# Four first-norm powers in one instruction, a wait on a layer's rows at tile 20, and new places for the steps

**Trace summary.** How to read it: one execution, slowest core, us unless ns; L and a number is a source line. 1 busy time by engine, 2 the same in 40 slices (tenths; PEclk the granted TensorE clock), 3 DMA queues, 4 the chain that set the end, 5 groups by cost and what they waited for, 6 DMA issues and landing times.

```text
span 488.3 us, 17374 instructions; the slowest of 8 cores (482.9 to 488.3 us)
## 1 busy us (share of the span) xinstructions
PE 424.2 (87%) x6919; PEld 243.8 (50%) x6919; DVE 383.3 (78%) x1058; ACT 357.8 (73%) x989; POOL 221.9 (45%) x487
## 2 busy tenths in 40 slices
PE   6978998888998889998789998889998899979987
PEld 4623555523555523556424555434466344438876
DVE  5869985699984799885799875799974899985552
ACT  3679994599994599983699973699874799944341
POOL 4844566343565344565444465314475363551100
PEclk9989999999999999999999999999999999997999
DMA  4442500113000121000130000130021100000000
GB/s 92 140 132 65 194 9 12 27 26 82 3 15 9 26 61 45 3 18 9 28 84 18 3 19 11 27 97 3 3 85 34 26 15 3 3 1 2 1 11 12
DMA packets 26624, 17.78 MB, mean 36 GB/s; under 512 B 21784, under 2 KB 23204, under 8 KB 26160
## 3 DMA queue, kind: packets, MB, share of 16 engines
q1 hardware_dynamic: 26256, 16.61, 12.7%
q10 hardware_dynamic: 288, 0.07, 0.1%
HBM read 11.69 MB, written 0.26 MB: 24 GB/s over the span
## 4 chain that ended last, share of the span: by engine, by line
PE 25%; ACT 24%; DVE 21%; POOL 13%; issue 11%; DMA 3%; SPq 1%; ACTq 0%; POOLq 0%; DVEq 0%
ACT ex L907 21%; DVE negmax L661 13%; PE m L966 6%; POOL rstd L447 4%; PE mean L1098 2%; PE sc L1079 2%; PE sc L1137 2%; DMA row<-rows 2%; PE m L1137 2%; PE sc L1003 2%; DVE bn L601 1%; POOL rw L512 1%; PE m L1166 1%; PE sc L966 1%; POOL qf L483 1%
## 5 line engine op out<-in xcount | busy, mean ns | idle before, releaser
L907 ACT ACTIVATE ex<-sc,negmax 128x512 f32<-128x512 f32 x384 | 260.8, 727 | 19.3 <-DVE negmax L661 18.8
L661 DVE TENSOR_REDUCE negmax<-sc 128x1 f32<-128x512 f32 x384 | 244.6, 678 | 15.1 <-PE sc L1079 11.8
L1079 PE MATMUL sc<-kb,qb 96*32 96x512 bf16 x1536 | 137.0, 385 | 25.4 <-ACT ex L907 22.4
L1098 PE MATMUL mean<-ex,rw 128*32 128x512 f32 x768 | 101.2, 600 | 1.5 <-POOL rw L512 1.3
L1079 PEld LDWEIGHTS sc<-kb,qb 96*32 96x32 bf16 x1536 | 41.2, 95 | 106.6 <-ACT ex L907 88.0
L907 ACT ACTIVATION_READ_ACCUMULATOR ex<-sc,negmax 128x1 f32 x384 | 94.0, 245 | 0.0
L512 POOL TENSOR_TENSOR rw<-sel_sb,zinv 128x128 f32<-128x128 f32 x90 | 35.8, 398 | 122.7 <-DVE zinv L666 122.7
L447 POOL TENSOR_TENSOR rstd<-veps,nhalf 128x1 f32<-128x1 f32 x80 | 44.7, 560 | 82.0 <-DVE veps L610 81.6
L1021 PE MATMUL sc<-lay_sb 128*32 128x256 bf16 x460 | 27.1, 276 | 2.9 <-ACT ex L907 2.3
L859 ACT ACTIVATE kb<-m 96x512 bf16<-96x512 f32 x17 | 10.0, 590 | 26.0 <-PE m L1003 24.3
L1098 PEld LDWEIGHTS mean<-ex,rw 128*32 128x32 f32 x768 | 22.5, 110 | 11.9 <-POOL rw L512 4.2
(11 more groups left out here) (178 smaller groups left out, 709.1 us busy)
## 6 DMA issues: line engine op xcount, KB each, us to landing
qb<-qp SPq DMA_DIRECT2D x284, 16.0 KB
row<-rows SPq DMA_DIRECT2D x6, 448.0 KB, 6.1
fh_raw<-fh SPq DMA_DIRECT2D x2, 1024.0 KB, 6.1
w_sb<-w1t SPq DMA_DIRECT2D x6, 256.0 KB, 2.9
w_sb<-w2t SPq DMA_DIRECT2D x6, 256.0 KB, 3.7
g_sb<-gmat SPq DMA_DIRECT2D x1, 1024.0 KB, 7.2
wqk_sb<-wqk SPq DMA_DIRECT2D x1, 640.0 KB, 4.5
lay_sb<-lay SPq DMA_DIRECT2D x1, 576.0 KB, 5.8
```

Source lines behind the costliest of these rows:

```text
L661: nc.vector.tensor_reduce(negmax[:, s % RT:s % RT + 1], sc[s % NS][:, :], AX, ALU.max, negate=True).then_inc(max_ready, 1)
L907: nc.scalar.activation(ex[:, s % ET, :], sc[s % NS][:, :], ACT.Exp, bias=negmax[:, c:c + 1], accum_out=zsum[:, c:c + 1]).then_inc(exp_read ...
L1079: ins = nc.tensor.matmul(sc[s % NS][h * QS:h * QS + QS, :], qb[t % 2][:, h % 2, 2 * g + h // 2, q0:q0 + QS], kb[t % 2][:, 2 * g + h // 2, ...
L1098: ins = nc.tensor.matmul(mean[n * QS:(n + 1) * QS, :], rw[:, s % RT, :], ex[:, s % ET, :], start=(g == 0), stop=(g == NG - 1))
```

**Timings so far.**

| what | value |
| --- | --- |
| median of 3 runs | 490.65 us (489.92 to 490.83) |
| profiled execution, its own time | 490.11 us |
| its span, slowest core | 488.3 us (all cores 482.9 to 488.3) |
| busy: PE, VectorE (DVE), ScalarE (ACT), GpSimd (POOL) | 424.2, 383.3, 357.8, 221.9 us |
| chain that ended last, by engine | PE 25%, ACT 24%, DVE 21%, POOL 13%, issue 11% |
| chain that ended last, by line | exponential L907 21%, maximum L661 13%, rstd L447 4% |
| exponential L907, 384 tiles | mean 727 ns of one |
| maximum L661, 384 tiles | mean 678 ns of one |
| rstd L447, 80 instructions of one column | mean 560 ns of one, 44.7 us in sum |
| granted TensorE clock, 20 to 33 us, and 425 to 450 us | 0.87 and 0.86; 1.00 in the other long stretches |

**Computes.**

```python
# per core: x (512, 128); D=6 layers, 16 heads of DH=8, F=512
def layer(h, p):
    q, k = h @ wq.T + bq, h @ wk.T + bk              # split into 16 heads
    scores = einsum('blhd,bmhd->bhlm', q, k) / sqrt(DH)
    w_avg = softmax(scores, -1).mean(axis=1)         # mean over the heads
    new_w = softmax(w_avg + rel[None], -1)           # rel: a fixed decay
    h1 = ln(h + new_w @ h, l1w, l1b)
    h2 = ln(h1, l2w, l2b)
    ff = relu(h2 @ w1.T + b1) @ w2.T + b2
    return ln(h2 + ff, l3w, l3b)

x = x + six_layers(layernorm(x))                     # "the first norm"
n = layernorm(x)
g = silu(n @ w1.T * s1) * (n @ w2.T * s2)
g = gelu(g @ h1.T * t1); g = gelu(g @ h2.T * t2)
out = x + g @ w3.T * s3
```

**Modification.** The four powers that make `rstd` of the first norm, one instruction for each column, become one instruction on four columns; it waits for all four variances, and `nhalf` grows to four columns. VectorE and GpSimd wait for the layer's loads at tile 20 (`BT + NS`) in place of tile 8, and the sum `rb` of two of the layer's rows moves with it. All the places in `STEPS`, `FINAL` and `NET` are new, and so are the counts of spare matmuls: `TILE_WARM` has 28 in a layer in place of 29, `FINAL_WARM` 65 in place of 48. Of the tables only a few lines are shown.

```diff
@@ -37,51 +37,52 @@
...
 STEPS = {
...
-    "sum_last": ("PE", 4.6, 4, 3.9, 3.4), "exp_mean": ("ACT", 6.3, 6.9, 6, 14.8), "turn_mean": ("PE", 7.7, 7.3, 7, 15.2),
-    "relative": ("DVE", 8.5, 10.1, 6.8, 7.8), "attend": ("PE", 11.5, 11, 11.3, 19), "residual": ("DVE", 13.4, 12.5, 12.7, 10.6),
-    "stats1": ("DVE", 14.2, 12.8, 13.1, 10.8), "aggr1": ("DVE", 14.3, 13.2, 13.1, 12.7),
...
-    "lay": ("PE", 48.4, 72.8, 117.4, 250.9), "lay_low": ("ACT", 60.6, 69.6, 136.2, 246.5),
...
+    "sum_last": ("PE", 4.2, 4, 4.7, 3.5), "exp_mean": ("ACT", 6.1, 6.8, 6, 18.8), "turn_mean": ("PE", 7.5, 7.3, 7.4, 9.3),
...
+    "residual": ("DVE", 12.8, 12.6, 12.6, 29.6), "stats1": ("DVE", 13.8, 13.4, 13.3, 32.4),
...
+    "lay_low": ("ACT", 52, 79.5, 190.8, 349.6), "lay_high": ("ACT", 52.9, 115.1, 205.7, 358.7),
...
 FINAL = {
...
-    "sum_last": (4, 3.2, 3.4, 4.2), "exp_mean": (6.9, 6.4, 5.9, 7.1), "turn_mean": (6.9, 7.2, 6.7, 5.8),
...
+    "sum_last": (4, 4.1, 3.6, 4.2), "exp_mean": (6, 6, 5, 12.1), "turn_mean": (7.7, 6.9, 6.2, 5.3),
...
 WARM = {
...
-    "turn_mean": (2, 0, 1), "attend": (3, 0, 0), "turn2": (2, 1, 1), "up": (0, 0, 0), "down": (1, 0, 4), "turn3": (0, 4, 3),
-    "project": (0, 4, 0), "lay": (2, 0, 4), "turn_y": (0, 0), "gates": (0, 0),
+    "turn_mean": (0, 0, 2), "attend": (2, 0, 0), "turn2": (4, 4, 1), "up": (0, 0, 0), "down": (0, 2, 4), "turn3": (1, 4, 3),
+    "project": (2, 4, 4), "lay": (4, 2, 4), "turn_y": (0, 0), "gates": (0, 0),
...
-TILE_WARM = "0011223000100001110000010000000012200021000000000221000000000000"
-FINAL_WARM = "0110303212100111221103300000001100013230000000000000101020000000"
+TILE_WARM = "0001311211000100231000000100000022021231000000001301000000000000"
+FINAL_WARM = "2333113301001310211002111101000011022232000000000100000110000003"
...
@@ -98,13 +99,13 @@
...
-    "join": ("DVE", -0.6, 40.7, 6.3, 2), "stats_y": ("DVE", 1.6, 43, 5, 2), "aggr_y": ("DVE", 2.4, 44.2, 5.6, 2),
...
-    "finish": ("DVE", 159.2, 383.7, 3.6, 2),
+    "join": ("DVE", 0.2, 46.5, 7.4, 2), "stats_y": ("DVE", 5.3, 50.9, 4.4, 2), "aggr_y": ("DVE", 6, 52.9, 3.8, 2),
...
+    "finish": ("DVE", 162.6, 426.9, 7.5, 2),
...
@@ -228,7 +229,7 @@
         mv = sb("mv", [P, 5, NT, 2])
         rstd = sb("rstd", [P, 5, NT])
         minus, veps = sb("minus", [P, 5, NT]), sb("veps", [P, 5, NT])
-        nhalf = sb("nhalf", [P, 1])
+        nhalf = sb("nhalf", [P, NT])
         t1, h1, h2a, h2 = (sb(n, [P, NT, E]) for n in ("t1", "h1", "h2a", "h2"))
         h2t = sb("h2t", [P, NT, P])
         relu = sb("relu", [P, 2, CH, P])
@@ -444,7 +445,7 @@
             def power(k, i, n):
 
                 gp.wait_ge(veps_ready[k], n + 1)
-                nc.gpsimd.tensor_tensor(rstd[:, k, i:i + 1], veps[:, k, i:i + 1], nhalf[:, :], ALU.pow).then_inc(rstd_ready[k], 1)
+                nc.gpsimd.tensor_tensor(rstd[:, k, i:i + 1], veps[:, k, i:i + 1], nhalf[:, 0:1], ALU.pow).then_inc(rstd_ready[k], 1)
 
             def split_up_bias():
 
@@ -466,8 +467,8 @@
 
                 nc.gpsimd.tensor_scalar(wqk_sb[:, u, 0, :], wqk_sb[:, u, 0, :], DH ** -0.5, 0.0, ALU.mult, ALU.add).then_inc(scaled_wq, 1)
 
-            for i in range(NT):
-                power(3, i, i)
+            gp.wait_ge(veps_ready[3], NT)
+            nc.gpsimd.tensor_tensor(rstd[:, 3, :], veps[:, 3, :], nhalf[:, :], ALU.pow).then_inc(rstd_ready[3], 1)
             gp.wait_ge(first_loaded, 32)
             scale_queries(0)
             nc.gpsimd.tensor_scalar(col[:, :, C_BQ:C_BQ + 1], col[:, :, C_BQ:C_BQ + 1], DH ** -0.5, 0.0, ALU.mult, ALU.add) \
@@ -556,7 +557,7 @@
             for t in range(D):
                 for slot in slots(t):
                     j = tile_at(slot)
-                    if j == 2 * NS:
+                    if j == BT + NS:
                         gp.wait_ge(layer_loaded[t % 2], 48 * (t // 2) + 48)
                         nc.gpsimd.tensor_tensor(rb[:, t % 2, :], row[:, t % 2, R_B2, :], row[:, t % 2, R_FF, :], ALU.add).then_inc(rb_ready, 1)
                         gp.wait_ge(rb_ready, t + 1)
@@ -644,7 +645,7 @@
             for i in range(NT):
                 spread(3, i, i, EPS, False)
             for i in range(NT):
-                dve.wait_ge(rstd_ready[3], i + 1)
+                dve.wait_ge(rstd_ready[3], 1)
                 normalize(hc[0][:, i, 0:E], xin[:, i, :], 3, i).then_inc(xn_ready, 1)
             dve.wait_ge(first_loaded, 32)
             dve.wait_ge(scaled_wq, 2)
@@ -744,7 +745,7 @@
                 for slot in slots(t):
                     j = tile_at(slot)
                     if j is not None:
-                        if j == NS * 2:
+                        if j == BT + NS:
                             dve.wait_ge(layer_loaded[t % 2], 48 * (t // 2) + 48)
                         score_max(t, j)
                     for z in sums_known(slot):
@@ -874,7 +875,7 @@
                 nc.scalar.dma_start(qb[0][r:r + DH, hh, :, tokens(0)], qp[P // 2 * hh:P // 2 * hh + P // 2, 0, part, :]).then_inc(q_loaded[0], 16)
 
             act.wait_ge(ones_ready, 2)
-            nc.scalar.activation(zsum[:, 0:1], nhalf[:, :], ACT.Exp).then_inc(table_loaded, 1)
+            nc.scalar.activation(zsum[:, 0:1], nhalf[:, 0:1], ACT.Exp).then_inc(table_loaded, 1)
             act.wait_ge(table_loaded, 1)
             features(0, 0)
             features(0, 1)
```

More of the change, by code:

```diff
@@ L38 @@
 STEPS = {
-    "sum_last": ("PE", 4.6, 4, 3.9, 3.4), "exp_mean": ("ACT", 6.3, 6.9, 6, 14.8), "turn_mean": ("PE", 7.7, 7.3, 7, 15.2),
-    "relative": ("DVE", 8.5, 10.1, 6.8, 7.8), "attend": ("PE", 11.5, 11, 11.3, 19), "residual": ("DVE", 13.4, 12.5, 12.7, 10.6),
[4 rows of a table removed]
-    "norm2": ("any", 22.6, 21.8, 22.5, 53.8), "token_bias": ("POOL", 23.5, 29.3, 36.6, 37.6),
-    "turn2": ("PE", 23.4, 23.3, 43.2, 43.7), "h2t": ("ACT", 24.2, 24.5, 46.3, 43.3), "up": ("PE", 24.9, 25.1, 48.1, 75.6),
-    "relu_low": ("ACT", 28.1, 28.8, 50.4, 52.7), "relu_high": ("ACT", 0.3, 4, 9.5, 85), "down": ("PE", 27.8, 27.8, 49.4, 95.5),
@@ L49 @@
-    "add": ("DVE", 29.7, 29.7, 69.2, 107), "stats3": ("DVE", 30.3, 31.6, 78.6, 116.9), "aggr3": ("DVE", 31.3, 31.6, 79.1, 156.2),
[3 rows of a table removed]
-    "split_k": ("DVE", 50.1, 42.9, 109.6, 197.1), "split_q": ("POOL", 44, 103.4, 139.3, 167.2),
-    "lay": ("PE", 48.4, 72.8, 117.4, 250.9), "lay_low": ("ACT", 60.6, 69.6, 136.2, 246.5),
-    "lay_high": ("ACT", 59.7, 85.8, 167, 266.7),
+    "sum_last": ("PE", 4.2, 4, 4.7, 3.5), "exp_mean": ("ACT", 6.1, 6.8, 6, 18.8), "turn_mean": ("PE", 7.5, 7.3, 7.4, 9.3),
+    "relative": ("DVE", 8.6, 10.8, 7.7, 16.2), "attend": ("PE", 11.4, 11.6, 10.8, 16.5),
@@ new lines @@
+    "residual": ("DVE", 12.8, 12.6, 12.6, 29.6), "stats1": ("DVE", 13.8, 13.4, 13.3, 32.4),
[6 rows of a table added]
+    "relu_high": ("ACT", 1.8, 17.8, -0.8, 122.8), "down": ("PE", 28.1, 30.9, 59.1, 178.5),
+    "add": ("DVE", 29.8, 30.9, 99.8, 167.8), "stats3": ("DVE", 29.8, 31.1, 101.3, 185.7),
[3 rows of a table added]
+    "qf": ("ACT", 38.5, 54.9, 184.1, 328.2), "split_k": ("DVE", 42.1, 60.8, 173, 253.9),
+    "split_q": ("POOL", 48.3, 78.6, 169.6, 304.1), "lay": ("PE", 50.1, 76.7, 197, 358.9),
+    "lay_low": ("ACT", 52, 79.5, 190.8, 349.6), "lay_high": ("ACT", 52.9, 115.1, 205.7, 358.7),
@@ L56 @@
 }
 FINAL = {
-    "sum_last": (4, 3.2, 3.4, 4.2), "exp_mean": (6.9, 6.4, 5.9, 7.1), "turn_mean": (6.9, 7.2, 6.7, 5.8),
-    "relative": (8.8, 8.3, 10, 8.2), "attend": (9.8, 7.4, 10.2, 6.4), "residual": (12.4, 8.9, 11.5, 11.2),
[5 rows of a table removed]
-    "relu_high": (23.3, 31.1, 87.5, 28.2), "down": (29.7, 26.9, 37, 30.7), "add": (34.7, 29, 40.5, 36),
-    "stats3": (39.9, 29.9, 40.6, 38.3), "aggr3": (40.5, 30.8, 41.2, 40.1), "spread3": (41.9, 30.9, 41.7, 42.4),
-    "power3": (38.8, 32.5, 45, 73.2), "norm3": (43.1, 33.1, 53, 44),
+    "sum_last": (4, 4.1, 3.6, 4.2), "exp_mean": (6, 6, 5, 12.1), "turn_mean": (7.7, 6.9, 6.2, 5.3),
@@ L71 @@
+    "relative": (8.6, 8.2, 10.1, 12.5), "attend": (10.5, 8.2, 9.8, 6.8), "residual": (12.2, 10.1, 12, 15.7),
[5 rows of a table added]
+    "relu_high": (27.7, 38.3, 103, 34.2), "down": (34, 27.8, 56.3, 58.9), "add": (36.9, 29.7, 40, 37.8),
+    "stats3": (36.9, 30.1, 41.5, 39.3), "aggr3": (38.3, 30.3, 44.4, 44.6), "spread3": (38.6, 31.6, 52.2, 49.8),
+    "power3": (40.4, 32.5, 63.4, 93.5), "norm3": (42.6, 34.2, 52.4, 53.9),
 }
 WARM = {
-    "turn_mean": (2, 0, 1), "attend": (3, 0, 0), "turn2": (2, 1, 1), "up": (0, 0, 0), "down": (1, 0, 4), "turn3": (0, 4, 3),
@@ L99 @@
 NET = {
-    "join": ("DVE", -0.6, 40.7, 6.3, 2), "stats_y": ("DVE", 1.6, 43, 5, 2), "aggr_y": ("DVE", 2.4, 44.2, 5.6, 2),
[L102 to L106, removed]
-    "finish": ("DVE", 159.2, 383.7, 3.6, 2),
+    "join": ("DVE", 0.2, 46.5, 7.4, 2), "stats_y": ("DVE", 5.3, 50.9, 4.4, 2), "aggr_y": ("DVE", 6, 52.9, 3.8, 2),
+    "spread_y": ("DVE", 6.2, 54, 4.5, 2), "power_y": ("POOL", 6.3, 136.2, 8.8, 2), "norm_y": ("DVE", 10.9, 62.8, 0.9, 2),
```

(5 more changed lines are left out.)

**Forecast.** One chain was taken to bound the start, exponentials and maxima each layer's middle, and a chain over all engines each end. 490.65 - 3.5 (3.1 pause, 0.4 powers) - 0.7 (new places) = 486.4 us, range 483.6 to 489.4.

**Outcome.** Run time stayed within half a per cent, up by 0.34%.

The kernel became slower: a median of 492.44 us (15 runs) beside 490.68 us (15 runs) for the kernel before on the same chips, a ratio of 1.0034 (95% interval 1.0022 to 1.0045), some 1.7 us. One run of the kernel before, 520.82 us, fell in a slower state of the chip and is left out of the ratio. The profiled execution took 492.3 us, with a span of 490.5 us on the slowest core, core 3.

A forecast was written before the change was run, and what follows sets the result against it.

The forecast's parts named there:

- the new places counted as a gain of 0.7 us: Layer ends: a better order may give a few tenths of a microsecond a layer; 0.7 us in all, as easily none.
- strongest way to the other side: New places cost about 0.7 us at each of six layer ends, or TensorE's clock falls: 491.5 us; chance of slower 0.07.
- 3.1 us for the pause at tile 8: Layer 0: waiting for rows at tile 20 removes ScalarE's idles of 2.10 us and, after TensorE's clock drop, 0.96 us.
- 0.4 us for the four powers at once: Start: one four-column instruction takes 0.5 to 0.7 us, but transposes and spare products limit the first projection's gain to 0.4 us.

The follow-up runs named there:

- the early part of the change alone: All tables of places and spare matmuls put back in the changed kernel; only the single power instruction and the wait at tile 20 stay: 490.19 us, ratio 0.9981.

**Why the prediction was wrong.**

**Main cause.** The new places of the steps make each of the layers end later. Layers 1 to 4 take 72.38 us each where they took 71.67 us, 2.85 us in all, and layer 0's end grew too, by 1.04 us (24.23 in place of 23.19 us). With the places of layers 0 to 4 put back alone a layer took 71.79 us and the kernel 490.58 us beside 491.44 us for the kernel before. With all places and counts of spare matmuls back, and only the single power instruction and the wait at tile 20 left of the change, a layer took 71.68 us and the kernel 490.19 us beside the same 491.44 us. The largest single piece found is one place: GpSimd splits the second block's queries (1.6 us) ahead of two powers that VectorE waits for at the layer's end; the first starts only when the split ends, and VectorE passes its delay on to the second. Moved behind them, with nothing else changed on any engine, a layer took 71.95 us, 0.43 us less, and the kernel 0.9992 of the kernel before (0.9977 to 1.0007) where the whole change took 1.0034 (1.0022 to 1.0045). Of the remaining 0.28 us a layer, some 0.11 us goes with added spare matmuls (the gap was 23.31 us with them and 23.19 us without them); 0.17 us lies in other places, and which was not found.

**The step that failed first: the new places counted as a gain of 0.7 us.** The forecast said that they could not be priced and that a better order "may" give tenths of a microsecond a layer. Together with the new counts of spare matmuls they cost about 0.7 us on each layer; from the last exponential to the end 1.25 us came back (54.91 in place of 56.16 us). Two cores of the kernel before had lost some 2.2 us there with a granted clock of 0.50; without them and the two slower cores of the changed kernel it is 1.04 us. In place of 0.7 us gained, all the new places and counts cost 2.6 us (1.0034 with them, 0.9981 without), which is 3.3 us of the 6.0 us between the forecast of 486.4 us and the measured 492.44 us. The forecast's strongest way to the other side named just this, 0.7 us at each layer end with an end at 491.5 us, and its size for a layer was right. Its chance was not: 0.07 for slower. So many new places whose effect no row bears on deserve a wide range on both sides.

**The step that failed second: 3.1 us for the pause at tile 8.** The mechanism held: VectorE's wait for the rows at tile 8 of layer 0, and ScalarE's with it, is gone, and the granted clock, which had fallen to 0.50 after the pause (30 to 32 us), stays at 1.00 between 28 and 32 us. The size did not. The wait that comes last there is now another: at tile 16 TensorE waits 1.75 us for the second block's query copies, and ScalarE idles for 1.00 us. And the 3.1 us were read from one core. Over the eight cores, tile 32 of layer 0 began at 43.78 us in place of 45.51 us, 1.7 us sooner with the start included. The metric is the slowest core, and in five of the eight traces that is one that began after 24 us; a late core had no pause to lose: in the trace of the kernel before one had begun its exponentials at 23.65 us and went through tile 8 without waiting. With the single power instruction and the wait at tile 20 alone the kernel gained 0.9 us (0.9981, 0.9955 to 1.0006), not 3.5, and even that is not clear of no gain.

**A small step, 0.4 us for the four powers at once, was mis-sized.** The one instruction took 1.02 us, not the forecast 0.5 to 0.7 us, and the first projection came at 8.93 us in place of 9.08 us, 0.15 us sooner. What it had waited for last was the scaling of the query bias, right behind that of the weights.

**What was not foreseen.** After the change TensorE stalls for 1.2 to 3.3 us on six of the eight cores at tile 48 of layer 0, in the middle of a group of matmuls with no wait between them. Tiles 40 to 47, up to the first exponential behind the stall, took 9.01 us in place of 7.07 us on average. With the final network's loads moved later no core stalled, and three of the eight came early enough to have met it. The 10 us ahead of it had the DMA engines 95% busy and no instruction transfer started in them; the next one, of 16 KB, ended at 57.55 us, and TensorE went on 1.44 us later. All 25 such stalls in the traces end 1.2 to 1.6 us after such a transfer. The Trainium skill, "Runtime: NRT & Kernel Launch", section "Instruction fetch mechanics", says that each engine's instructions are refilled in blocks of 16 KiB over a DMA queue of its own while the current block runs, a cost that is mostly hidden. The block size agrees with the trace (one packet, 0.02 MB), but here the cost was not hidden: 3.21 us on TensorE. That the late block was TensorE's own is inferred from this timing; no row names the engine that a block is for. What it cost the kernel's time stays open, since the kernel without it took 492.81 us (1.0019, 0.9993 to 1.0044) beside the changed kernel's 1.0034, and the two intervals overlap.

**What to carry to other kernels.**

On an in-order engine, what an operation costs is also what it stands ahead of: look at the last chain of a stage for a queued instruction whose input was ready, and move what is ahead of it, not the instruction itself to where it must be waited for. Here moving the split behind the two powers gave 0.43 us a layer, and moving two powers ahead of other work of GpSimd cost 0.91 us. Read a pause at the start on every core before counting it, since a metric of the slowest core pays only what the latest core loses; and look for the next thing that would be waited for when a wait is taken away.

**What the runs showed of the hardware.**

- GpSimd's power on 4 columns took 1.02 us in one instruction, and on one column about 0.55 us, so columns are not nearly free on it: some 0.16 us for each further one, an estimate from these two.
- The first block's query copies landed at quite different times on the cores of one execution, all with the same program: the first exponential began between 18.98 and 23.65 us in the trace of the kernel before, and between 19.68 and 26.61 us in that of the kernel with the early part of the change alone. TensorE had waited 2.2 to 5.0 us for the copies on the five cores of the two that began after 22 us.
- An instruction transfer of 16 KB can come late behind loads: with 2.57 MB moved in 10 us ahead of it, it ended at 57.55 us, and with the loads held back at 51.77 to 52.55 us. It is missed at a place that goes by the number of matmuls, 721 in every trace, and only by cores that come to it early: with all places and spare counts put back three cores still stalled 1.0 to 1.2 us, and with the places of layers 0 to 4 alone put back five did, up to 2.3 us.
- VectorE's last instruction of a norm at the layer's end (128x128) took 0.53 to 0.54 us where GpSimd started an addition of two 128x128 tiles 0.06 to 0.07 us ahead of it, and 0.35 to 0.36 us where GpSimd ran a conversion or nothing; so in the rows at layer 2's end of core 3 in four traces.
